# Cross-attention in a two-layer decoder: the exponential of a tile in one piece of sixteen heads, after the copy of the product with V

## The chip, the cores and the metric

One core of a Trainium2 chip runs the whole program in one launch. The metric is device time in microseconds (us) of one execution. Every engine (TensorE for matrix products, VectorE, ScalarE, GpSimd and SyncE, which starts transfers) runs its own list of instructions in order, and they meet at semaphores only.

## What is computed

Sixteen tiles of 128 rows by 128 features go through two layers, each a sequence mixer (layer 0 a scan, layer 1 a retention), a cross-attention and a feed-forward part, with a residual sum and a layer norm behind each. The change lies in the cross-attention, which both layers have. For layer 1 the reference is:

```python
qh = (q @ Wq.T + bq).reshape(B, SQ, 16, 8).transpose(0, 2, 1, 3)
kh = (k @ Wk.T + bk).reshape(B, SKV, 16, 8).transpose(0, 2, 1, 3)
vh = (v @ Wv.T + bv).reshape(B, SKV, 16, 8).transpose(0, 2, 1, 3)
attn = softmax(einsum('bhqd,bhkd->bhqk', qh, kh) * 8 ** -0.5, axis=-1)
out = einsum('bhqk,bhkd->bhqd', attn, vh)
x = layernorm(x + out.reshape(...) @ Wo.T + bo)
```

Queries come from the tile (128 rows), keys and values from a context of 120 rows. Layer 0 does the same with an additional mask over the keys.

## The kernel before

**Tiles and steps.** A tile has 16 heads of width 8. Its scores are 128 x 1920 numbers (16 heads by 120 keys), held as two halves of eight heads, 128 x 960 each. The work on the tiles is a software pipeline written by hand: each engine has a function `step(j, par)` for step t = 2j + par, in which it works on tile t + 2 (projections), t + 1 (scores, row maxima and exponential), t (transposing the probabilities and the product with V) and t - 1 (normalising, output projection, residual, layer norm). In the code u is 16 times the layer plus t. The first steps (-2 to 3 in layer 0) and the last ones are written out, those between run in a loop with two steps to a pass. Steps 14 and 15 are placed in the next part of the program: in layer 0 between the first instructions of the experts, in layer 1 between the first ones of the feed-forward part. At the start of layer 1 the steps -2 to 1 stand between the last ones of the retention, and behind step 1 TensorE and ScalarE prepare the weights of the feed-forward part (ScalarE's copies L974 to L980, which put them back from PSUM).

**One step on each engine, in its order.**

- TensorE: scores of tile t + 1 (L1645, in layer 0 with mask products L1650 and L1659); transposes of the inputs of t + 2 (L1686, L1687); sorting of the heads of t - 1 (L1694, needs ScalarE's copy L843 of that tile); transposes of the probabilities of tile t, 16 in four groups r = 0 to 3 of four heads (`probs_T`, L1672); projections of t + 2 (L1701 to L1703) between groups 1 and 2; L1709; the product with V of tile t (L1719, 16 small products, semaphore `a_pv`); output projection of t - 1 (L1724).
- VectorE: for each half of the scores of t + 1 the row maximum (L1176) and the subtraction (L1178, semaphore `a_sub`, which rises by one for each half); between the halves the normalising of t - 1 (L1192, L1196); then in layer 0 the mask; then residual and statistics of the layer norm of t - 1 (L1014, L1021, L1026), which wait for L1724; then the copy L1215.
- ScalarE: L818, four copies L809 of the transposed probabilities (behind the groups of L1672), L827 and L828 between them, L836, then the exponential of heads 0 to 7 of tile t + 1 (`probs(u + 1, ., 0)`), then the copy L843 of the product with V of tile t (waits for `a_pv`, releases `a_po`), then the exponential of heads 8 to 15 (`probs(u + 1, ., 1)`). The exponential is L801 in layer 0 (its scale comes from a column of SBUF, semaphore `a_esc`) and L803 in layer 1 (its scale is a constant). It raises `a_exp` by one for each half.
- GpSimd: the expanded keys (L489) and the rest of the layer norm.

TensorE's wait for the exponential stands in `probs_T`, once for each half:

```python
if r % 2 == 0:
    pe.wait_ge(a_exp, 2 * u + r // 2 + 1)
```

The functions that the change touches, and what calls them:

Of the kernel before, what the change touches and what calls it, by code (L numbers as in the profile page):

```python
# [17 lines left out]
ACT = mybir.ActivationFunctionType  # L18
# [3 lines left out]
NH, HD = 16, 8  # L22
# [20 lines left out]
def build(nc, a, out):  # L43
    ctx = ExitStack()
    with ctx:
# [3 lines left out]
        def sem(name):  # L49
            return ctx.enter_context(nc.semaphore(name))  # L50
# [44 lines left out]
        def carve(cols, dt=F32):  # L95

            v = arena[:, off[0]:off[0] + cols]
            off[0] += cols
            assert off[0] <= NT * E
            return v if dt == F32 else v.bitcast(dt)  # L100
# [42 lines left out]
        escale = carve(2).rearrange("p (b n) -> p b n", b=2)  # L143
# [6 lines left out]
        sc = carve(2 * NH * SK).rearrange("p (b h n) -> p b h n", b=2, h=NH)  # L150
# [82 lines left out]
        a_xs, a_xr, a_tr, a_xT, a_qkv, a_qk, a_v, a_kexp, a_mb, a_esc = (sem(f"a_{n}") for n in ("xs", "xr", "tr", "xT", "qkv", "qk", "v", "kexp", "mb", "esc"))  # L233
        a_s, a_max, a_sub, a_exp, a_pt, a_ptc, a_pv, a_po, a_sel = (sem(f"a_{n}") for n in ("s", "max", "sub", "exp", "pt", "ptc", "pv", "po", "sel"))
# [53 lines left out]
        def ok(t):  # L288
            return not isinstance(t, int) or 0 <= t < NT
# [9 lines left out]
        def num(x):  # L299
            return isinstance(x, int)  # L300
# [341 lines left out]
        def _(act):  # L642
            A = act.activation
# [148 lines left out]


            def attention(lay, ln0):
                def probs(u, par, hf):
                    act.wait_ge(a_sub, 2 * u + hf + 1)
                    v = sc[:, par, 8 * hf:8 * hf + 8, :]
                    if lay == 0:
                        if hf == 0:
                            act.wait_ge(a_esc, u + 1)  # L800
                        A(v, v, ACT.Exp, scale=escale[:, par, :]).then_inc(a_exp, 1)  # L801
                    else:
                        A(v, v, ACT.Exp, scale=HD ** -0.5).then_inc(a_exp, 1)  # L803

                def probsT(u, par, r):
                    act.wait_ge(a_pt, 4 * u + r + 1)
                    if r == 0 and not (num(u) and u < 2):
                        act.wait_ge(a_pv, u - 1)
                    act.copy(pT[0:SK, par, 4 * r:4 * r + 4, :], bank[0:SK, 6 + r % 2, :].rearrange("p (h n) -> p h n", h=4)).then_inc(a_ptc, 1)  # L809

                def step(j, par):
                    t = 2 * j + par
                    u = NT * lay + t
                    if ok(t + 2):
                        act.wait_ge(a_tr, u + 3)
                        if not (num(u) and u < 0):
                            act.wait_ge(a_qkv, u + 1)
                        act.copy(xT[:, par, 0:P + SK], bank[:, 0, 0:P + SK]).then_inc(a_xT, 1)  # L818
                    if ok(t):
                        probsT(u, par, 0)  # L820
                        probsT(u, par, 1)
                    if ok(t + 2):
                        act.wait_ge(a_qkv, u + 3)
                        if not (num(u) and u < 0):
                            act.wait_ge(a_s, 2 * u + 2)
                            act.wait_ge(a_kexp, u + 1)
                        A(qT[:, par, :], bank[:, 0, 0:P], ACT.Identity, bias=ab[:, lay, 0:1])  # L827
                        A(kT[:, par, :], bank[:, 0, P:P + SK], ACT.Identity, bias=ab[:, lay, 1:2]).then_inc(a_qk, 1)  # L828
                    if ok(t):
                        probsT(u, par, 2)  # L830
                        probsT(u, par, 3)
                    if ok(t - 1):
                        act.wait_ge(a_ot, u)
                        if not (num(u) and u < 3):
                            act.wait_ge(a_out, u - 2)
                        act.copy(oT[:, 1 - par, :], bank[:, 1, 0:D]).then_inc(a_otc, 1)  # L836
                    if ok(t + 1):
                        probs(u + 1, 1 - par, 0)
                    if ok(t):
                        act.wait_ge(a_pv, u + 1)  # L840
                        if not (num(u) and u < 2):
                            act.wait_ge(a_sel, u - 1)
                        act.copy(poT[:, par, :, :], bank[:, 6, :].rearrange("p (r n) -> p r n", r=4)).then_inc(a_po, 1)  # L843
                    if ok(t + 1):
                        probs(u + 1, 1 - par, 1)
                return step

            act.wait_ge(ld_attn, 16 * 12)
# [1206 lines left out]
```

## Time and profile before

| | us |
|---|---|
| median of 3 runs | 973.14 |
| lowest and highest run | 966.71, 979.87 |
| the profiled execution | 970.44 |
| its span in the profile | 968.5 |
| busy in the span: TensorE products | 811.9 (84%) |
| VectorE | 759.5 (78%) |
| ScalarE | 533.4 (55%) |
| GpSimd | 572.0 (59%) |

The span runs from the first to the last instruction of the profile; 1.9 us of the execution lie outside it. Rows of the timeline give the start in us from the span's start, the duration in us, the engine (PE is TensorE, PEld its loading of weights, DVE VectorE, ACT ScalarE), the line of the kernel, the operation, its output and inputs, their sizes, how many instructions in a row the line stands for, and in brackets how long the engine was idle before it and who ended that. Layer 0's cross-attention fills about 248 to 372 us, layer 1's about 796 to 940 us.

### The profile page before, as it was taken

What the parts mean: (1) busy time and instruction counts of PE and PEld (TensorE: products, weight loads), DVE (VectorE), ACT (ScalarE), POOL (GpSimd) and SP (SyncE); (2) the same over time, 40 slices, a digit from 0 to 9 for tenths busy, and PEclk for the clock granted to TensorE, in tenths of its full rate; (3) what the DMA queues carried; (4) which work ended last, traced back from release to release, by engine and by line L of the source; (5) the groups of instructions that cost most, each with busy time, mean ns of one, the idle gap of its engine ahead of it and who ended that gap; (6) DMA issues with size and microseconds to landing.
All of it is one profiled execution on the core that took longest, in us unless ns stands there. A gap on an engine that the chain in (4) does not pass through costs nothing.

```text
span 968.5 us, 15932 instructions
## 1 busy us (share of the span) xinstructions
PE 811.9 (84%) x5330; PEld 486.7 (50%) x5330; DVE 759.5 (78%) x1127; ACT 533.4 (55%) x1050; POOL 572.0 (59%) x518
## 2 busy tenths in 40 slices
PE   6948999998899994888878779999758877898987
PEld 2313343442567662222222238999546655676665
DVE  3754999999799973899999965998538878398925
ACT  2654867765488871767777643111212225388862
POOL 0325999994244443799999976775335532144424
PEclk9976999999999997899999979999969976799999
DMA  4300000000000000000000032011000000000001
GB/s 127 78 0 0 1 0 1 0 1 0 21 17 20 15 1 1 1 0 0 1 0 0 1 110 66 6 49 29 7 0 0 1 4 8 4 11 10 3 2 44
DMA packets 23346, 15.55 MB, mean 16 GB/s; under 512 B 9225, under 2 KB 19694, under 8 KB 23166
## 3 DMA queue, kind: packets, MB, share of 16 engines
q1 hardware_dynamic: 22862, 14.35, 5.5%
q8 instruction: 30, 0.49, 0.2%
q10 hardware_dynamic: 432, 0.53, 0.2%
q14 instruction: 22, 0.18, 0.1%
HBM read 13.81 MB, written 1.05 MB: 15 GB/s over the span
## 4 chain that ended last, share of the span: by engine, by line
PE 33%; DVE 27%; POOL 17%; issue 15%; ACT 5%; DMA 1%; DVEq 1%; ACTq 0%; POOLq 0%; SPq 0%
POOL slots L509 4%; POOL arena L514 4%; DVE arena L1103 4%; POOL spare L522 4%; DVE X L1033 3%; PE bank L1572 3%; PE bank L1672 3%; DVE slotsT L1103 3%; PE bank L1719 2%; DVE arena L1176 2%; POOL spare L526 2%; DVE spare L1103 2%; PE bank L1645 2%; DVE lnst L1021 2%; ACT arena L809 2%
## 5 line engine op out<-in xcount | busy, mean ns | idle before, releaser
L1176 DVE TENSOR_REDUCE arena<-bank 128x8 f32<-128x960 f32 x64 | 73.6, 1150 | 19.0 <-PE bank L1645 16.2
L439 POOL TENSOR_TENSOR arena<-slots,arena 128x2048 f32<-128x2048 f32 x16 | 72.1, 4527 | 27.2 <-ACT slots L759 13.8
L707 ACT ACTIVATE bank<-arena 128x508 f32<-128x508 f32 (+1 forms) x128 | 83.1, 685 | 9.1 <-DVE slotsT L1103 3.6
L1741 PE MATMUL bank<-phiT,xT 128*128 128x512 f32 x128 | 75.3, 672 | 9.7 <-DVE slots L1256 9.7
L809 ACT COPY arena<-bank 120x512 f32<-120x512 f32 x128 | 68.9, 592 | 18.2 <-PE bank L1672 18.0
L514 POOL TENSOR_TENSOR arena<-slotsT,mxp 128x2048 f32<-128x2048 f32 x16 | 72.4, 4525 | 8.3 <-DVE mxp L1245 8.0
L1178 DVE TENSOR_TENSOR arena<-bank,arena 128x960 f32<-128x960 f32 x64 | 74.1, 1157 | 2.2
L1103 DVE TENSOR_TENSOR_SCAN arena<-bank,arena 128x1024 f32<-128x1024 f32 x32 | 71.4, 2269 | 4.4 <-issue 3.8
L489 POOL TENSOR_TENSOR arena<-arena,hm 128x480 f32<-128x480 f32 x32 | 31.6, 988 | 72.8 <-ACT arena L828 72.8
L1672 PE MATMUL bank<-ident,arena 128*120 128x128 f32 x512 | 68.5, 278 | 1.3 <-ACT arena L809 1.3
L1767 PE MATMUL bank<-slots,X 128*128 128x512 f32 x128 | 62.3, 632 | 7.7 <-POOL slots L509 7.7
L1572 PE MATMUL bank<-arena,ident 128*128 128x512 f32 x128 | 63.7, 621 | 2.5 <-DVE arena L1103 2.5
L1672 PEld LDWEIGHTS bank<-ident,arena 128*120 128x120 f32 x512 | 59.5, 141 | 2.2 <-issue 2.2
L1850 PE MATMUL bank<-phiT,slotsT 128*128 128x128 f32 x512 | 59.8, 275 | 0.0
L409 POOL TENSOR_SCALAR lnve<-lnmv 128x1 f32<-128x1 f32 x32 | 7.1, 223 | 88.4 <-DVE lnmv L1026 88.4
L1850 PEld LDWEIGHTS bank<-phiT,slotsT 128*128 128x128 f32 x512 | 58.4, 192 | 0.0
L509 POOL TENSOR_TENSOR slots<-slots,rD 128x1728 f32<-128x1728 f32 x16 | 49.6, 3101 | 12.7 <-DVE rD L1264 12.7
L922 ACT COPY slotsT<-bank 128x512 f32<-128x512 f32 x32 | 17.2, 589 | 68.3 <-PE bank L1831 68.3
L759 ACT COPY slots<-bank 128x512 f32<-128x512 f32 x56 | 32.8, 586 | 39.1 <-PE bank L1562 35.7
L401 POOL TENSOR_SCALAR lnve<-lnmv 128x1 f32<-128x1 f32 (+2 forms) x41 | 15.3, 373 | 62.4 <-DVE lnmv L1026 62.4
L439 POOL TENSOR_TENSOR spare<-slots,arena 128x2048 f32<-128x2048 f32 x8 | 36.2, 4531 | 21.9 <-ACT slots L698 18.6
L1033 DVE TENSOR_SCALAR X<-lny,lnmv,lnrs 128x128 f32<-128x128 f32 (+1 forms) x48 | 43.6, 928 | 6.9 <-POOL lnrs L403 6.8
(267 smaller groups left out, 2182.1 us busy)
## 6 DMA issues: line engine op xcount, KB each, us to landing
rC<-in_ctx SPq DMA_DIRECT2D x32, 60.0 KB, 1.7
arena<-in_x SPq DMA_DIRECT2D x4, 256.0 KB, 2.8
arena<-in_c_decay SPq DMA_DIRECT2D x1, 1024.0 KB, 4.9
rC<-in_mask_Bx1xSxS_ik SPq DMA_DIRECT2D x16, 60.0 KB, 1.8
out<-X SPq DMA_DIRECT2D x3, 256.0 KB, 2.3
arena<-in_L_attn_W_in ACTq DMA_DIRECT2D x1, 256.0 KB, 3.7
arena<-in_L_attn_conv_w ACTq DMA_DIRECT2D x1, 256.0 KB, 4.4
arena<-in_L_ffn_W_fc SPq DMA_DIRECT2D x1, 256.0 KB, 2.7
```

What stands on the lines that cost most here:

```text
L439: pool.tensor_tensor(hb[(2 * q + c) % 4].rearrange("p (s n) -> p s n", s=4), Bb[:, q % 2, :].rearrange("p (s n) -> p s n", s=4), mid(dtx_a ...
L509: pool.tensor_tensor(v, v, bc(rD[:, t % 2, 0:NE - NA].unsqueeze(2), PS), ALU.mult).then_inc(e_Dn, 1)
L514: pool.tensor_tensor(EC[:, t, :].rearrange("p (n s) -> p n s", s=PS), lgc[:, t % 2, :].rearrange("p (n s) -> p n s", s=PS), mid(mxp[:, t % ...
L707: ins = A(bank[:, 2 * hf + i, :].rearrange("p (j n) -> p j n", j=GT)[:, :, 1:P], dt_all[:, c, ds(GW * g, GW)].rearrange("p (j n) -> p j n" ...
L809: act.copy(pT[0:SK, par, 4 * r:4 * r + 4, :], bank[0:SK, 6 + r % 2, :].rearrange("p (h n) -> p h n", h=4)).then_inc(a_ptc, 1)
L1103: dve.tensor_tensor_scan(h, bank[:, 2 * hf:2 * hf + 2, :].rearrange("p b n -> p (b n)"), h, 0.0, ALU.mult, ALU.add).then_inc(m_h, 1)
L1176: RED(m.rearrange("p b h n -> p b (h n)"), s, AX.X, ALU.max).then_inc(a_max, 1)
L1178: TT(sc[:, par, 8 * hf:8 * hf + 8, :].rearrange("p (b h) n -> p b h n", b=2), s, m.to_broadcast([P, 2, 4, SK]), ALU.subtract).then_inc(a_s ...
L1572: ins = MM(bank[:, 4 + c, :], I, hb[(2 * q + c) % 4][:, GW * n:GW * n + GW], start=False, stop=(q == 3 and n == 3))
L1672: ins = pe.transpose(bank[0:SK, 6 + r % 2, P * i:P * i + P], sc[:, par, 4 * r + i, :], I)
L1741: MM(bank[:, to, :], xT[:, t % 2, 0:P], phiT[:, 512 * i:512 * i + 512], start=True, stop=False)
L1850: ins = MM(bank[:, 6 + par, 0:D], slotsT[:, par, c, :], Yt[:, c, :], start=(c == 0), stop=(c == EC_N - 1))
```

## The change

ScalarE no longer does the exponential in two halves around the copy of the product with V. `probs` takes all sixteen heads of a tile at once, waits for both subtractions (`a_sub` at 2u + 2), and raises `a_exp` by two. It is called once, behind the copy. TensorE's waits in `probs_T` are unchanged, so both of them are now met by the end of the one instruction.

```diff
-                def probs(u, par, hf):
-                    act.wait_ge(a_sub, 2 * u + hf + 1)
-                    v = sc[:, par, 8 * hf:8 * hf + 8, :]
+                def probs(u, par):
+                    act.wait_ge(a_sub, 2 * u + 2)
+                    v = sc[:, par, :, :]
                     if lay == 0:
-                        if hf == 0:
-                            act.wait_ge(a_esc, u + 1)
-                        A(v, v, ACT.Exp, scale=escale[:, par, :]).then_inc(a_exp, 1)
+                        act.wait_ge(a_esc, u + 1)
+                        A(v, v, ACT.Exp, scale=escale[:, par, :]).then_inc(a_exp, 2)
                     else:
-                        A(v, v, ACT.Exp, scale=HD ** -0.5).then_inc(a_exp, 1)
+                        A(v, v, ACT.Exp, scale=HD ** -0.5).then_inc(a_exp, 2)
...
-                    if ok(t + 1):
-                        probs(u + 1, 1 - par, 0)
                     if ok(t):
                         act.wait_ge(a_pv, u + 1)
                         if not (num(u) and u < 2):
                             act.wait_ge(a_sel, u - 1)
                         act.copy(poT[:, par, :, :], bank[:, 6, :].rearrange("p (r n) -> p r n", r=4)).then_inc(a_po, 1)
                     if ok(t + 1):
-                        probs(u + 1, 1 - par, 1)
+                        probs(u + 1, 1 - par)
```

On ScalarE, in layer 0's step t = 1 (names: L818 copies the transposed inputs, L809 the transposed probabilities, L843 the product with V, L801 is the exponential), before:

```order
231 L818 COPY xT<-bank 128x248 [waits a_qkv,a_tr]
232 L809 COPY arena<-bank 120x512 [waits a_pt] x2
233 L827 ACTIVATE arena<-bank,ab 128x128 [waits a_kexp,a_s,a_qkv]
234 L828 ACTIVATE arena<-bank,ab 128x120
235 L809 COPY arena<-bank 120x512 [waits a_pt] x2
236 L836 COPY arena<-bank 128x128 [waits a_ot]
237 L801 ACTIVATE arena<-arena 128x960 [waits a_esc,a_sub]
238 L843 COPY arena<-bank 128x512 [waits a_pv]
239 L801 ACTIVATE arena<-arena 128x960 [waits a_sub]
240 L818 COPY xT<-bank 128x248 [waits a_qkv,a_tr]
```

The same step in the changed kernel, whose line numbers are one to three lower there:

```order
229 L817 COPY xT<-bank 128x248 [waits a_qkv,a_tr]
230 L808 COPY arena<-bank 120x512 [waits a_pt] x2
231 L826 ACTIVATE arena<-bank,ab 128x128 [waits a_kexp,a_s,a_qkv]
232 L827 ACTIVATE arena<-bank,ab 128x120
233 L808 COPY arena<-bank 120x512 [waits a_pt] x2
234 L835 COPY arena<-bank 128x128 [waits a_ot]
235 L840 COPY arena<-bank 128x512 [waits a_pv]
236 L800 ACTIVATE arena<-arena 128x1920 [waits a_esc,a_sub]
237 L817 COPY xT<-bank 128x248 [waits a_qkv,a_tr]
```

The first half has left its place ahead of the copy of the product with V, and the whole now stands between that copy and the next step's first one.

On ScalarE, at step t = 1 of layer 1, ahead of the copies of the feed-forward weights (L974 to L980), before:

```order
560 L809 COPY arena<-bank 120x512 [waits a_pt] x2
561 L836 COPY arena<-bank 128x128 [waits a_out,a_ot]
562 L803 ACTIVATE arena<-arena 128x960 [waits a_sub]
563 L843 COPY arena<-bank 128x512 [waits a_sel,a_pv]
564 L803 ACTIVATE arena<-arena 128x960 [waits a_sub]
565 L974 COPY arena<-bank 16x512 [waits f_wt]
566 L976 COPY arena<-bank 16x128 [waits f_wt]
```

And in the changed kernel:

```order
547 L808 COPY arena<-bank 120x512 [waits a_pt] x2
548 L835 COPY arena<-bank 128x128 [waits a_out,a_ot]
549 L840 COPY arena<-bank 128x512 [waits a_sel,a_pv]
550 L802 ACTIVATE arena<-arena 128x1920 [waits a_sub]
551 L971 COPY arena<-bank 16x512 [waits f_wt]
552 L973 COPY arena<-bank 16x128 [waits f_wt]
```

Here the first of the weight copies stands behind a whole exponential, where it stood behind half of one.

## Rows read from the trace of the kernel before

**Rows 1.** ScalarE by line and form: count, busy us, mean ns of one, idle before
```profile
L801 ACT ACTIVATE arena<-arena 128x960 f32<-128x960 f32 x32 | 36.3, 1133 | 1.8 <-DVE arena L1178 1.8
L803 ACT ACTIVATE arena<-arena 128x960 f32<-128x960 f32 x32 | 33.3, 1041 | 0.6 <-DVE arena L1178 0.5
L889 ACT ACTIVATE slots<-slots 128x2048 f32<-128x2048 f32 x16 | 30.6, 1911 | 2.8 <-DVE slots L1256 2.7
```

**Rows 2.** Timeline of one step in layer 0's loop
```profile
301.02 1.08 PE L1719 MATMUL bank<-arena 120*32 120x128 f32 x32
...
302.17 0.61 ACT L843 COPY arena<-bank 128x512 f32<-128x512 f32 x1
...
302.65 1.12 ACT L801 ACTIVATE arena<-arena 128x960 f32<-128x960 f32 x1
...
305.01 1.04 PE L1672 MATMUL bank<-ident,arena 128*120 128x128 f32 x8
...
308.03 1.08 PE L1719 MATMUL bank<-arena 120*32 120x128 f32 x32
```

**Rows 3.** Timeline of one step in layer 1, and a later residual sum
```profile
843.58 1.08 PE L1719 MATMUL bank<-arena 120*32 120x128 f32 x32 [0.34 <-ACT arena L809]
...
847.26 1.04 PE L1672 MATMUL bank<-ident,arena 128*120 128x128 f32 x8
...
851.77 0.29 DVE L1014 TENSOR_TENSOR lny<-bank,xr 128x128 f32<-128x128 f32 x1 [0.21 <-PE bank L1724]
```

**Rows 4.** Timeline of layer 0's first steps: product with V, next transposes
```profile
260.87 1.08 PE L1719 MATMUL bank<-arena 120*32 120x128 f32 x32
...
263.97 1.04 PE L1672 MATMUL bank<-ident,arena 128*120 128x128 f32 x8
...
266.98 1.08 PE L1719 MATMUL bank<-arena 120*32 120x128 f32 x32
...
270.52 1.04 PE L1672 MATMUL bank<-ident,arena 128*120 128x128 f32 x8
```

**Rows 5.** Timeline of layer 1's first steps, up to the feed-forward weights
```profile
817.60 1.01 ACT L803 ACTIVATE arena<-arena 128x960 f32<-128x960 f32 x1
...
818.72 1.04 PE L1672 MATMUL bank<-ident,arena 128*120 128x128 f32 x8
...
821.69 1.08 PE L1719 MATMUL bank<-arena 120*32 120x128 f32 x32 [0.29 <-ACT arena L809]
...
824.72 0.58 ACT L974 COPY arena<-bank 16x512 f32<-16x512 f32 x1 [0.23 <-PE bank L1938]
...
825.50 0.49 PE L1943 MATMUL bank<-ident,arena 128*128 128x128 f32 x2 [0.60 <-ACT arena L976]
```

**Rows 6.** Timeline of the end of layer 0's attention
```profile
357.36 1.12 ACT L801 ACTIVATE arena<-arena 128x960 f32<-128x960 f32 x1
...
358.35 0.28 ACT L857 COPY xT<-bank 128x128 f32<-128x128 f32 x1
...
358.69 0.33 PE L1737 MATMUL bank<-ident,X 128*128 128x128 f32 x1 [1.15 <-ACT xT L857]
```

**Rows 7.** Timeline of the end of layer 1's attention
```profile
916.52 1.08 PE L1719 MATMUL bank<-arena 120*32 120x128 f32 x32 [0.29 <-ACT arena L809]
...
919.46 1.04 PE L1672 MATMUL bank<-ident,arena 128*120 128x128 f32 x8
...
922.26 1.08 PE L1719 MATMUL bank<-arena 120*32 120x128 f32 x32
...
925.15 0.57 ACT L987 COPY arena<-bank 128x512 f32<-128x512 f32 x1
...
925.77 3.70 PE L1972 MATMUL bank<-arena 128*128 128x512 f32 x8 [1.57 <-ACT arena L987]
```

**Rows 8.** Transposes at the lower clock; 828 to 841 us, granted clock third from last
```profile
839.36 1.92 PE L1672 MATMUL bank<-ident,arena 128*120 128x128 f32 x8
...
828.00:841.00 13.00, 12.05 (x43) 8.34 (x43) 2.59 (x4) 2.00 (x4) 0.00 (x0) 0.51 0.02 5
```

## The prediction

> **What bounds the kernel now.** I read the page first: TensorE is busy 84% of the span, VectorE 78%, ScalarE 55%, so ScalarE's busy time as such is no bound, and merging two of its instructions is worth nothing unless they lie on a path. Then the chain of waits: through the attention it goes by TensorE and VectorE, with ScalarE in it for the copies L809 and, at the end of layer 1, for one exponential. Then the timeline of single steps, which decides. The reader is to follow one loop, the only one through the changed lines: product with V of tile t on TensorE (L1719), copy of it (L843), exponential of tile t + 1 (L801 or L803), transposes of its probabilities (L1672), next product with V.
>
> In layer 0's loop the product with V ends at 302.10 (301.02 + 1.08), the copy starts at 302.17, the second half at 302.65 and ends at 303.77, and the transposes that need it start at 305.01 [rows 2]. So the exponential has 1.24 us to spare, and the gap from the end of one product to the next transposes is 2.91. TensorE fills that gap with its own work: output projection, scores, masks, input transposes, sorting of heads. In layer 1 the product ends at 844.66, the transposes start at 847.26: a gap of 2.60 [rows 3]. Two places are tighter. At the start of layer 0 the gap is 2.02 (261.95 to 263.97), and one step later 2.46 (268.06 to 270.52) [rows 4]. In step 13 of layer 1, with no projections left, it is 1.86 (917.60 to 919.46) [rows 7].
>
> **What one exponential of 1920 costs.** No row shows it. The halves take 1.133 us in layer 0 and 1.041 in layer 1; a full 2048 in layer 1's form takes 1.911 [rows 1]. The slope between 960 and 2048 is (1.911 - 1.041) / 1088 = 0.80 ns a column, so 960 more columns cost 0.77 us: 1.90 in layer 0, 1.81 in layer 1. From above, two whole halves bound it: 2.27 and 2.08. From below, it can hardly be under the 960 columns' own 1.13 and 1.04. I take 1.90 and 1.81, by the row of 2048, which is nearest.
>
> **The new loop through ScalarE.** After the product with V: 0.07 us until the copy starts and 0.48 from its start to the exponential's [rows 2], then the exponential, then at most 0.11 until TensorE starts (818.61 to 818.72 in [rows 5]). Layer 0: 0.07 + 0.48 + 1.90 + 0.11 = 2.56. Layer 1: 2.47. These are floors for the gaps above. The copy itself comes no later than before: the half that ran ahead of it is gone from its path.
>
> **Part by part.**
> - Layer 0, loop: floor 2.56 against a gap of 2.91. The gap is shorter in every other step, but what counts is the whole loop: the transposes and the next product with V take 4.10 us (305.01 to 309.11), so through ScalarE it is 4.10 + 2.56 = 6.66, and a step is 7.01 long (301.02 to 308.03, [rows 2]). Nothing: VectorE's two maxima, two subtractions and small work hide it. It would be felt only if the loop through ScalarE grew past 7.01.
> - Layer 1, loop: 2.47 against 2.60. Nothing, with 0.13 to spare. That is thin, and here it would be felt: the residual sum on VectorE already waits for TensorE (0.21 us idle, [rows 3]). With the upper bound of the exponential the floor is 2.74, and each of some 13 steps costs 0.14: +1.8.
> - Queued behind the exponential on ScalarE is the next step's copy L818. It waits for TensorE's input transposes, which stand just ahead of the sorting of heads and of L1672 at 305.01; the new exponential, started at 302.65, ends at 304.55 [rows 2]. Hidden.
> - Layer 0, first steps: 2.56 - 2.02 = +0.54, then 2.56 - 2.46 = +0.10 in each of three written-out steps, +0.3. Both on the path, since VectorE and TensorE are equally tight there. Bounds: 0 if VectorE hides them, +2.0 with the exponential at 2.27.
> - Layer 0, end: the last exponential started at 357.36, and L857, for which TensorE waits 1.15 us, follows at 358.35 [rows 6]. The new one can start some 0.2 earlier, since its wait for the last subtraction remains, and runs 0.77 longer: +0.6. The step before it, without projections, loses 0 to 0.6 (the latter is layer 1's, below); I take 0.3. Together +0.9.
> - Layer 1, first steps: the exponential started at 817.60 ends at 819.41 instead of 818.61: +0.80, at once on the transposes. The product with V at 821.69 moves to 822.49 and ends at 823.57; copy at 823.64, exponential at 824.12, 1.81 long. Only behind it comes L974, the first of the weight copies, which ran at 824.72. The next instruction of ScalarE starts about 0.13 ahead of the recorded end of an exponential (357.36 + 1.12 = 358.48 against 358.35, [rows 6]), so 825.80: +1.1. Queued behind it are L976 and through it TensorE's L1943, which waits for ScalarE [rows 5], and then the weights' whole chain. All of it on the path. Bounds: +0.7 (half an exponential less) to +1.6.
> - Layer 1, end: 2.47 - 1.86 = +0.61 in step 13. Product with V of step 14 ends at 923.34 + 0.6 = 923.94, exponential at 924.49, next instruction at 924.49 + 1.81 - 0.13 = 926.17; that is L987, before at 925.15, for which TensorE waits 1.57 us [rows 7]: +1.0. Bounds: +0.6 to +1.6.
> - The first exponential of each layer waits for both subtractions instead of the first alone, and so ends 0.77 us later than the second half did. The transposes of tile 0 stand behind scores, masks and inputs of the next step in layer 0, and behind the retention's last steps in layer 1. Nothing.
>
> The Trainium skill, page "ScalarE: Activation LUTs", section "Rules for kernel authors", says to budget about 0.3 us for each ACTIVATE beside about 0.83 ns a column. The slope here agrees (0.80), and so does the fixed part (1.041 - 0.77 = 0.27). By that rule alone 32 instructions fewer would be worth some 9 us; whether they are is the rival below.
>
> **Sum.** Layer 0: 0.5 + 0.3 + 0.9 = 1.7. Layer 1: 1.1 + 1.0 = 2.1. Together +3.8 us, on the profiled execution's 970.44: 974.2. The median of the runs shown is 2.7 above that execution, on which the same sum gives 976.9. I say 976.
>
> **Rivals.**
> 1. *The wait takes over every step.* The exponential costs two whole halves, or the copy doesn't start earlier than now (it starts at 302.17, and in layer 1 some 0.2 later after its product than in layer 0). Then layer 1's floor is 2.7 and its 13 steps cost 0.1 to 0.15 each, +1.8, layer 0's stay hidden (4.10 + 2.93 = 7.03 against 7.01), and the ends cost 0.3 more at six places, +1.8: 974.2 + 3.6, with the median's offset about 980. For it: layer 1's margin of 0.13. Against it: the row of 2048.
> 2. *The fixed cost comes back.* If ScalarE were the bound, 32 x 0.27 = 8.7 us would be saved: 961.7, or 964 on the median. Against it: ScalarE is busy 55% of the span, and even ahead of L974 it waits 0.23 us for TensorE [rows 5].
> 3. *All hidden.* The ends vanish in waits of VectorE and GpSimd: 970.4, or 973 on the median. Against it: TensorE waits for ScalarE at three of the four places [rows 5 to 7].
> 4. *Slower by over 2%: the clock.* TensorE ran at half its clock (0.51 granted, 1.2 GHz) between 828 and 841 us, and eight transposes took 1.92 us in place of 1.04 [rows 3, 8]. A step has sixteen of them, +1.8, and by the same ratio its other products make about 3 us, an estimate. The steps' transposes now run at the full rate. If new waits ahead of the transposes let the clock fall in the loops, it decides from seven of the 28 steps on (21 us); eight cost 24: 1000. Against it: a gap that stays 2.5 to 2.9 us long and is filled with products.
>
> That the change doesn't do what it says is not likely: the order shows one instruction of 1920 columns in each step, behind the copy.
>
> **Numbers.** Forecast 0.57, rival 1 0.22, rival 2 0.05, rival 3 0.13, rival 4 0.03. The range for 8 in 10: rivals 1 and 3 give 973 to 980; the runs shown spread 6.5 us to either side of their median, so 967 to 985. Faster or slower by over 2% (19.5 us), about what a measurement of this kernel can tell from no change: 0.02 and 0.03; within 0.95.
>
> **What would show it.** Right: L800 and L802 of the changed kernel at 1.90 and 1.81 us; gaps from the product with V to the transposes of at least 2.47 to 2.56 everywhere, unchanged step lengths in both loops, and the shift between the two traces growing by about 0.8 and 0.9 us at the start and end of layer 0 and by 1.1 and 1.0 in layer 1. Wrong: an exponential over 2.0 us, a step of layer 1's loop longer than before, TensorE idle before L1672 in the loops, or a shift that is gone by the next stage.

## The result and the profile after

The changed kernel takes 979.06 us (median of 9 runs, 975.06 to 983.35), the kernel before 973.14 (9 runs): a ratio of 1.0073 with a 95% interval of 1.0045 to 1.0100, or +7.1 us (4.4 to 9.7). It is slower, clear of noise, and within the 2% that I called no change. The forecast was 976.0 with 967 to 985. Three single runs in a slower state of the chip (1128.1 and 1362.99 us of the kernel before, 982.31 us of the kernel `whole_inner` below) are left out of every comparison.

The profiled execution took 983.35 us (span 981.5); that is the slowest of the nine, so the two traces are compared place by place and not by their ends. ScalarE by line and form, of the changed kernel; it answers to [rows 1] (count, busy us, mean ns of one, idle before):

```profile
L800 ACT ACTIVATE arena<-arena 128x1920 f32<-128x1920 f32 x16 | 30.4, 1898 | 3.0 <-issue 3.0
L802 ACT ACTIVATE arena<-arena 128x1920 f32<-128x1920 f32 x16 | 28.9, 1807 | 1.4 <-DVE arena L1175 1.4
```

L800 and L802 are the exponentials of layer 0 and layer 1: 1.90 and 1.81 us, as worked out from the row of 2048 columns. The timeline of layer 0's first steps, which answers to [rows 4], and of one step of its loop, to [rows 2]:

```profile
260.55 1.08 PE L1716 MATMUL bank<-arena 120*32 120x128 f32 x32
...
262.17 1.90 ACT L800 ACTIVATE arena<-arena 128x1920 f32<-128x1920 f32 x1
...
264.13 1.09 PE L1669 MATMUL bank<-ident,arena 128*120 128x128 f32 x8 [0.31 <-ACT arena L800]
...
267.19 1.08 PE L1716 MATMUL bank<-arena 120*32 120x128 f32 x32
...
301.31 1.08 PE L1716 MATMUL bank<-arena 120*32 120x128 f32 x32
...
302.45 0.58 ACT L840 COPY arena<-bank 128x512 f32<-128x512 f32 x1 [0.86 <-PE bank L1716]
...
303.01 1.90 ACT L800 ACTIVATE arena<-arena 128x1920 f32<-128x1920 f32 x1
...
305.30 1.04 PE L1669 MATMUL bank<-ident,arena 128*120 128x128 f32 x8
```

In the first steps TensorE now names the exponential as what it waited for, and the gap from the product with V to the transposes is 2.50 (261.63 to 264.13) where it was 2.02. In the loop nothing is named: the product ends at 302.39, the transposes start at 305.30, the same gap of 2.91, with 0.39 us left behind the exponential. ScalarE, once busy with the first half here, waits 0.86 us for TensorE, and that costs nothing.

Layer 1's first steps, which answer to [rows 5], and a step of its loop, to [rows 3]:

```profile
828.67 1.81 ACT L802 ACTIVATE arena<-arena 128x1920 f32<-128x1920 f32 x1
...
830.53 1.09 PE L1669 MATMUL bank<-ident,arena 128*120 128x128 f32 x8 [0.58 <-ACT arena L802]
...
836.88 0.56 ACT L971 COPY arena<-bank 16x512 f32<-16x512 f32 x1
...
837.64 0.49 PE L1940 MATMUL bank<-ident,arena 128*128 128x128 f32 x2 [1.05 <-ACT arena L973]
...
855.63 1.08 PE L1716 MATMUL bank<-arena 120*32 120x128 f32 x32 [0.34 <-ACT arena L808]
...
857.26 1.81 ACT L802 ACTIVATE arena<-arena 128x1920 f32<-128x1920 f32 x1
...
859.33 1.04 PE L1669 MATMUL bank<-ident,arena 128*120 128x128 f32 x8
...
863.83 0.29 DVE L1011 TENSOR_TENSOR lny<-bank,xr 128x128 f32<-128x128 f32 x1 [0.21 <-PE bank L1721]
```

TensorE's wait ahead of the feed-forward weights grew from 0.60 to 1.05 us, on top of the 0.8 lost a step earlier. In the loop the transposes come 2.62 us after the product (856.71 to 859.33), against 2.60, and the wait of VectorE's residual sum is 0.21 as before.

The end of layer 0's attention, to [rows 6], with the experts' first products (L1738) behind it, and the end of layer 1's, to [rows 7]:

```profile
357.78 1.90 ACT L800 ACTIVATE arena<-arena 128x1920 f32<-128x1920 f32 x1
...
359.57 0.25 ACT L854 COPY xT<-bank 128x128 f32<-128x128 f32 x1
...
359.88 0.33 PE L1734 MATMUL bank<-ident,X 128*128 128x128 f32 x1 [2.02 <-ACT xT L854]
...
361.32 1.94 PE L1738 MATMUL bank<-phiT,xT 128*128 128x512 f32 x2
...
932.04 1.09 PE L1669 MATMUL bank<-ident,arena 128*120 128x128 f32 x8 [0.38 <-ACT arena L802]
...
936.47 1.81 ACT L802 ACTIVATE arena<-arena 128x1920 f32<-128x1920 f32 x1
...
938.18 0.58 ACT L984 COPY arena<-bank 128x512 f32<-128x512 f32 x1
...
938.81 1.55 PE L1969 MATMUL bank<-arena 128*128 128x512 f32 x3 [2.02 <-ACT arena L984]
```

TensorE waits 2.02 us at both ends, where it waited 1.15 and 1.57. One step earlier in layer 1, where there are no projections left, it waits 0.38 us for the exponential (932.04); before, no wait stood there (919.46 in [rows 7]).

The start of the same product with V in both traces, and how far the later one lies behind:

| place | before | change | shift |
|---|---|---|---|
| layer 0, step 0 (L1719) | 260.87 | 260.55 | -0.32 |
| step 1 | 266.98 | 267.19 | +0.21 |
| step 2 | 273.54 | 273.85 | +0.31 |
| steps 5 to 13, first and last | 293.98, 349.44 | 294.26, 349.76 | +0.28, +0.32 |
| step 14 | 355.50 | 356.16 | +0.66 |
| end wait, L1737 | 358.69 | 359.88 | +1.19 |
| step 15 | 364.75 | 367.53 | +2.78 |
| layer 1, step 0 | 815.98 | 827.05 | +11.07 |
| step 1 | 821.69 | 833.55 | +11.86 |
| feed-forward weights, L1943 | 825.50 | 837.64 | +12.14 |
| steps 2 to 13, first and last | 843.58, 916.52 | 855.63, 928.56 | +12.05, +12.04 |
| step 14 | 922.26 | 934.85 | +12.59 |
| end wait, L1972 | 925.77 | 938.81 | +13.04 |

The flat stretches are the two loops; the shift grows at four places. Two things stand out beside them: 1.6 us between L1737 and step 15, and 8.3 us between the attentions, in code that the change doesn't touch. The first is visible in the row of 361.32 above: two products of 512 columns took 1.94 us, where the kernel before has this row:

```profile
360.12 1.13 PE L1741 MATMUL bank<-phiT,xT 128*128 128x512 f32 x2
```

The windows of the two traces over 361 to 366 us, the changed kernel first (the granted clock, as a share of 2.4 GHz, is the third number from the end):

```profile
361.00:366.00 5.00, 4.81 (x17) 2.40 (x16) 0.55 (x2) 1.76 (x4) 0.00 (x0) 0.66 0.01 3
```

```profile
361.00:366.00 5.00, 4.45 (x57) 3.42 (x57) 0.55 (x2) 3.01 (x7) 0.00 (x0) 1.00 0.02 3
```

TensorE's clock was granted at 0.66 there, a mixture of 1.2 and 2.4 GHz, and at the full 2.4 GHz before the change. Whether that belongs to the change or to the run, one trace can't tell. Over all runs the mean granted clock is 0.918 for the change and 0.924 for the kernel before (its 81 runs recorded with the experiments).

### The profile page after: what moved, and what is told of

It is laid out like the page before. It is cut to its first block, busy times and chain, and to the rows that moved or that the text cites. A ratio compares the mean times of both kernels' runs of the same rounds, so it can differ in the third digit from the quotient of the medians.

```text
span 981.5 us, 15902 instructions
## 1 busy us (share of the span) xinstructions
PE 823.0 (84%) x5330; PEld 494.1 (50%) x5330; DVE 760.0 (77%) x1127; ACT 531.1 (54%) x1018; POOL 571.4 (58%) x518
## 3 DMA queue, kind: packets, MB, share of 16 engines
HBM read 13.81 MB, written 1.05 MB: 15 GB/s over the span
## 4 chain that ended last, share of the span: by engine, by line
PE 32%; DVE 28%; POOL 17%; issue 15%; ACT 6%; DMA 1%; DVEq 1%; ACTq 0%; POOLq 0%; SPq 0%
POOL slots L509 4%; DVE arena L1100 4%; POOL arena L514 4%; POOL spare L522 4%; DVE X L1030 3%; PE bank L1569 3%; PE bank L1669 3%; PE bank L1716 3%; DVE slotsT L1100 2%; DVE arena L1173 2%; DVE spare L1100 2%; POOL spare L526 2%; DVE lnst L1018 2%; PE bank L1847 2%; ACT arena L808 2%
## 5 line engine op out<-in xcount | busy, mean ns | idle before, releaser
L1738 PE MATMUL bank<-phiT,xT 128*128 128x512 f32 x128 | 76.3, 680 | 9.7 <-DVE slots L1253 9.7
L1847 PE MATMUL bank<-phiT,slotsT 128*128 128x128 f32 x512 | 61.9, 281 | 0.0
L1847 PEld LDWEIGHTS bank<-phiT,slotsT 128*128 128x128 f32 x512 | 60.7, 198 | 0.0
```

The costliest lines, as they stand in the source:

```text
L1738: MM(bank[:, to, :], xT[:, t % 2, 0:P], phiT[:, 512 * i:512 * i + 512], start=True, stop=False)
L1847: ins = MM(bank[:, 6 + par, 0:D], slotsT[:, par, c, :], Yt[:, c, :], start=(c == 0), stop=(c == EC_N - 1))
```

## The experiments

All times are compared with runs of the kernel before on the same chip. Two theories stood at the start. A: the length of the exponential on the path in the few steps where TensorE has little else to do. B: the move itself, a cost in each step.

### Both halves behind the copy

```diff
                     if ok(t + 1):
-                        probs(u + 1, 1 - par, 0)
...
                     if ok(t + 1):
+                        probs(u + 1, 1 - par, 0)
                         probs(u + 1, 1 - par, 1)
```

> The move without the merge: both halves of the exponential stand behind the copy of the product with V, as two instructions with a count each. Theory A (the cost of the change is the exponential's length on the path from the product with V to the next transposes, in the few steps where TensorE has little else to do): the transposes need the first half alone, so the floor of that gap is 0.06 + 0.48 + 1.13 + 0.06 = 1.73 us in layer 0 and 1.64 in layer 1, under every gap before (smallest 1.66 and 1.86). The early steps cost nothing. At the two ends and ahead of the feed-forward weights the next instruction of ScalarE comes later by 0.4 to 0.8 us each: +1.7 us in all over before. Theory B (the move itself is what costs, since ScalarE stands idle for 0.5 us in each step while it waits for the product with V): about the whole of the change's cost, +6 us.

Measured: 979.52 against 972.62 us, ratio 1.0067 (1.0043 to 1.0090): +6.5 us. As a number that is theory B's +6, and far from A's +1.7. The trace says otherwise of where it lies, and bears A out for the steps: the shift is flat from step 1 of layer 0 to step 14 (-2.02 to -1.97 us), and in step 13 of layer 1 the transposes (924.41) start before the second half ends (924.99). But at both ends the trace lost 3.4 and 2.2 us, where I had 0.4 to 0.8 each. The end of layer 1's attention in this kernel:

```profile
928.86 1.90 ACT L803 ACTIVATE arena<-arena 128x960 f32<-128x960 f32 x2
...
930.65 0.58 ACT L986 COPY arena<-bank 128x512 f32<-128x512 f32 x1
...
931.28 5.40 PE L1971 MATMUL bank<-arena 128*128 128x512 f32 x8 [2.12 <-ACT arena L986]
```

The wait grew by 0.55 us, from 1.57 to 2.12, which is inside the 0.4 to 0.8. Behind it the same eight products took 5.40 us instead of 3.70 [rows 7]. The granted clock of 928 to 940 us is 0.86 here and 1.00 before. So there was a third theory, A2: a longer wait of TensorE costs its own length, and then in many runs a lower clock behind it.

### The change in the inner steps alone, and in the outer steps alone

The diff is that of the inner steps alone; the other kernel has `whole = num(t) and t not in (2, 3, 12)`. In both, probs has a fourth argument n: it waits for a_sub at 2u + hf + n, covers 8n heads in one instruction, and raises a_exp by n, so that `probs(u + 1, 1 - par, 0, 2)` takes both halves at once.

```diff
+                    whole = not num(t) or t in (2, 3, 12)
-                    if ok(t + 1):
+                    if ok(t + 1) and not whole:
                         probs(u + 1, 1 - par, 0)
...
                     if ok(t + 1):
-                        probs(u + 1, 1 - par, 1)
+                        if whole:
+                            probs(u + 1, 1 - par, 0, 2)
+                        else:
+                            probs(u + 1, 1 - par, 1)
```

> The change in the loops and in steps 2, 3 and 12 alone (12 of 16 exponentials in layer 0, 11 or so in layer 1); the first and last steps keep the two halves around the copy. Theory A: no difference from before (within 0.5 us in the trace of the attention: every loop step 7.01 us a step in layer 0 and 6.57 and 6.72 in layer 1). Theory B and the rival of the prediction that each step pays: half of the cost or more, +3 to +6 us.

Measured: ratio 0.9988 (0.9962 to 1.0014), -1.2 us (-3.7 to +1.4). Eleven of the sixteen exponentials of each layer are merged and moved (the expectation had twelve in layer 0), and nothing is lost: the shift stays within 0.04 us from layer 0's step 5 to 14 (-1.38 to -1.34), and layer 1's loop keeps its +8.80 to 0.01. Theory B, which wanted at least +3, and the first rival of the prediction fall.

> The change in the first and last steps alone, the loops as before. Theory A: the whole cost of the change, +5 to +7 us over before, with the same shifts in the trace: about 0.6 at the first steps of layer 0, 0.3 and 1.2 at its end, 0.8 and 0.2 at the first steps of layer 1, 0.5 and 0.5 at its end. Theory B: half of it or less.

Measured: 979.52 us, ratio 1.0061 (1.0034 to 1.0089), +5.9 us. The outer steps carry the change's cost. In the trace: +0.53 and +0.09 at the start of layer 0, +0.34 in step 14, +0.80 and +0.24 at the start of layer 1, +0.55 in its step 14. The ends cost +3.1 and +2.1 in this trace, where I had 1.2 and 0.5: both with a lower clock behind waits of 2.03 and 2.02 us.

### The merge without the move

```diff
                     if ok(t + 1):
-                        probs(u + 1, 1 - par, 0)
+                        probs(u + 1, 1 - par, 0, 2)
...
-                    if ok(t + 1):
-                        probs(u + 1, 1 - par, 1)
```

> The merge without the move: one exponential of 1920 columns in the place of the first half, ahead of the copy of the product with V. It must wait for the second subtraction, and the copy, on which TensorE's sorting of heads waits, comes behind it. Theory A: the copy ends 0.06 + 1.67 + 0.61 us after the second subtraction, some 0.4 us behind the point where TensorE wants it in both loops; layer 1's 13 steps pay about 0.4 us each, layer 0's 0 to 0.4, so +6 to +12 us over before. If the place does not matter: the same as the change, +6.

Measured (6 runs): 985.33 us, ratio 1.0151 (1.0107 to 1.0196), +14.7 us, more than the +6 to +12 that I had allowed. The loops pay, as expected: the shift grows by about 0.25 us a step in layer 0 (-0.82 at step 1 to +2.39 at step 14) and by 0.34 in layer 1 (9.28 at step 2 to 12.71 at step 12, ten steps). A step of layer 1's loop in this kernel:

```profile
859.44 1.08 PE L1717 MATMUL bank<-arena 120*32 120x128 f32 x32 [0.20 <-ACT arena L809]
...
860.95 1.80 ACT L803 ACTIVATE arena<-arena 128x1920 f32<-128x1920 f32 x1 [0.91 <-DVE arena L1176]
...
862.66 0.57 ACT L843 COPY arena<-bank 128x512 f32<-128x512 f32 x1
...
863.35 0.65 PE L1692 MATMUL bank<-ident,arena 128*128 128x128 f32 x4 [0.50 <-ACT arena L843]
```

The exponential waits for the second subtraction (L1176 here), the copy waits for the exponential, and TensorE's sorting of heads (L1692) waits for the copy. So the place behind the copy is what makes the merge free in the loops: the product with V ends at 860.52, before the second subtraction at 860.85, and a copy that stands first can pass while ScalarE would wait. In this trace the steps up to step 14 lose 3.2 us in layer 0 and 4.6 from step 2 in layer 1, the first two steps of layer 1 lose 2.7, and the ends 3.6 and 0.9, behind waits of 2.29 and 2.43 us. The first steps and the ends were not in my sum.

### The change without one of its edges

The same switch as above, with `whole = not (num(t) and t == 14)`, which leaves the halves at the end, and with `whole = not (num(t) and t < 2)`, which leaves them at the start.

> The change everywhere but in step 14 of each layer, which keeps the two halves around the copy. So TensorE's wait for ScalarE's copies L857 and L987 at the end of each attention stays as before (1.15 and 1.57 us). Theory A2 (about half of the cost is the whole exponential ahead of these two copies: 1.2 and 0.5 us of wait each, and behind the longer wait TensorE's clock falls in most runs, which makes the first products of the next part 1 to 2 us longer): +2 to +3.5 us over before, against +6.5 of the change; the direct shifts that stay are 0.6 and 0.3 in layer 0, 0.8, 0.2 and 0.5 in layer 1. Rival (the clock has no part, and the direct shifts are all): the change costs 4.5, this 3.0. Rival 2 (the first steps carry it): no less than +5.

Measured: 975.32 us, ratio 1.0024 (1.0001 to 1.0046), +2.3 us, inside the range of A2. Taking the change back in one step of each layer removes 4.8 of its 7.1 us, where the rival, which counts direct shifts alone, had 1.5. By the two intervals that difference can be anything from 1.3 to 8.2 us, and the rival's +3.0 for this kernel lies inside the measured one: this run fits A2 better and doesn't exclude the rival. It excludes that the first steps carry the cost (+5).

> The change everywhere but in the steps -1, 0 and 1 of each layer, which keep the halves around the copy. The exponential ahead of the feed-forward weights is then the half again. Theory A2: the ends stay as they are in the change, +3.5 to +5 us over before; the shifts of 0.6 at the start of layer 0 and of 0.8 and 0.2 at the start of layer 1 are gone. Rival 2: +1 us or less.

Measured: 976.10 us, ratio 1.0040 (1.0014 to 1.0067), +3.9 us. By the medians' ratio the start is worth 3.2, but the intervals leave -0.5 to +6.9, so it is not clear of noise; the trace has 1.6 to 1.7 there. The two parts add up to 8.0 against 7.1, within their intervals.

### The wait at the ends made shorter

```diff
-                    if ok(t + 1):
+                    if ok(t + 1) and not (num(t) and t == NT - 2):
                         probs(u + 1, 1 - par, 1)
...
             copy_xT(0)
+            probs0(NT - 1, 1, 1)
             copy_A(0)
...
             copy_fx(0)
+            probs1(NT + NT - 1, 1, 1)
             gelu(0)
```

> Not the change but its opposite at the two ends: the kernel before, with the second half of the last tile's exponential moved behind ScalarE's copy L857 (layer 0) or L987 (layer 1), for which TensorE waits. The transposes that need that half come 3.5 and 4.9 us later in the trace of before, so they hide it. Theory A2: TensorE's waits of 1.15 and 1.57 us shrink by about 0.8 us each, and with a shorter wait the clock falls less often there: -1.6 to -4 us. Theory without the clock: -1.6. If the end is not on the path: 0.

Measured: 970.33 us, ratio 0.9980 (0.9957 to 1.0002), -1.9 us, near the -1.6 without the clock. The trace has both waits as predicted:

```profile
357.22 0.33 PE L1743 MATMUL bank<-ident,X 128*128 128x128 f32 x1 [0.35 <-ACT xT L861]
...
925.43 3.70 PE L1978 MATMUL bank<-arena 128*128 128x512 f32 x8 [0.68 <-ACT arena L992]
```

and the shifts at step 15 are -0.8 and -0.9 us. The same was done to the changed kernel, with its whole exponential:

> The change, with the last tile's whole exponential moved behind L857 and L987 as well. Theory A2: the end of both layers gets better than before by about 0.8 us each and keeps a full clock more often; left are the first steps (0.6 + 1.0) and the steps without projections (0.3 + 0.5): between -1 and +1.5 us against before, and 5 to 6 us under the change. Without the clock: +0.8, and 4 under the change.

Measured: 972.56 us, ratio 1.0008 (0.9982 to 1.0035). The change with this one instruction elsewhere costs nothing that can be measured (+0.8 us, -1.7 to +3.4); 6.3 us have gone, of which 1.7 is shorter waiting on TensorE at layer 0's end (2.02 to 0.36) and 1.35 at layer 1's (2.02 to 0.67). The time alone fits both theories; the 6.3 fits A2's 5 to 6 better than the 4 without the clock, within the intervals of both. The first steps' shifts are still there (+0.53 and +0.80).

### The wait at the ends made longer, with nothing else

The kernel before, with a copy of 768 columns into memory that nobody reads, ahead of `copy_xT(0)` and of `copy_fx(0)`:

```diff
+            act.copy(spare[:, 0:768], spare[:, 768:1536])
             copy_xT(0)
...
+            act.copy(spare[:, 0:768], spare[:, 768:1536])
             copy_fx(0)
```

> The kernel before, unchanged, with one more ScalarE copy of 768 columns (SBUF to SBUF, used by nobody, about 0.7 us from its start to the next one's) ahead of L857 and ahead of L987. It does nothing but lengthen TensorE's wait at the two ends from 1.15 and 1.57 to about 1.9 and 2.3 us. Theory A2 (a longer wait of TensorE at the ends costs its length, and the clock that falls behind it in most runs costs about as much again): +2.5 to +4.5 us over before, with a lower mean clock. Without the clock's part: +1.4. If the ends are hidden by what follows: 0.

Measured: 975.02 against 971.22 us, ratio 1.0040 (1.0020 to 1.0060), +3.9 us (1.9 to 5.8) for 0.73 us of waiting at each end. The interval leaves out the 1.4 of the theory without the clock. The trace, with the windows of 357 to 368 and 928 to 940 us:

```profile
357.57 0.33 PE L1739 MATMUL bank<-ident,X 128*128 128x128 f32 x1 [1.88 <-ACT xT L857]
...
359.34 2.08 PE L1743 MATMUL bank<-phiT,xT 128*128 128x512 f32 x2
...
931.29 5.40 PE L1974 MATMUL bank<-arena 128*128 128x512 f32 x8 [2.30 <-ACT arena L988]
```

```profile
357.00:368.00 11.00, 10.21 (x63) 6.06 (x64) 0.66 (x3) 4.88 (x11) 1.29 (x3) 0.69 0.01 1
...
928.00:940.00 12.00, 9.31 (x47) 5.47 (x39) 2.22 (x6) 9.26 (x15) 4.37 (x7) 0.86 0.00 1
```

No exponential was touched, and the picture of the change is here: waits about as long as its own, products at half the clock behind them, and 2.4 us more than the waits themselves, of which both places show their part. This is the one run that separates the clock from everything else that the change does.

The kernel with the late half ran once more, to narrow its interval:

> The same kernel as late_half, to bring its interval off no change: the second half of the last tile's exponential behind L857 and L987. Theory A2: the ratio to before is again 0.996 to 0.999, and both together exclude 1; the two waits of TensorE are 0.35 and 0.7 us again. If the first result was chance: a ratio over 1.

Measured: ratio 0.9990 (0.9971 to 1.0009). Over both, 24 runs have a mean of 970.90 us and 54 runs of the kernel before 972.06: -1.2 us, with a standard error of the difference of 0.5. Neither interval excludes no change by itself; both together do, narrowly (-2.2 to -0.2). The direct gain of 1.7 is in both traces (0.8 and 0.9 at the two ends). That the shorter waits also raise the clock is not borne out: the mean granted clock is 0.924 in the runs with them and in the runs without.

### The waits and the clock behind them in all traces

For each trace (the kernel before, the change, and the ten of the experiments) TensorE's wait at an end, and whether the products just behind it ran at the lower clock:

| kernel | end of layer 0: wait, lower clock | end of layer 1 |
|---|---|---|
| late_half, late_half_again, late_whole | 0.35, 0.36, 0.36: no | 0.68, 0.68, 0.67: no |
| before | 1.15: no | 1.57: no |
| whole_inner | 1.15: yes | 1.57: no |
| split_last | 1.48: no | 1.38: no |
| halves_behind | 1.87: yes | 2.12: yes |
| pause_ends | 1.88: yes | 2.30: yes |
| change | 2.02: yes | 2.02: no |
| whole_outer | 2.03: yes | 2.02: yes |
| split_first | 2.03: no | 2.02: yes |
| whole_ahead | 2.29: yes | 2.43: no |

Of the 12 waits of 1.6 us or less, one has a lower clock behind it; of the 12 of 1.87 or more, nine. It is not sure in either case, which is why one trace says little, and a mean over runs does.

The runs themselves give a second, rough reading. Among the 81 runs of the kernel before, a mean granted clock lower by 0.01 goes with 6.4 us more (correlation -0.87). By that slope, an estimate, the 6.9 us between the means of the change and of the kernel before are 4.1 of clock and 2.8 of something else; it gives 4.6 and 2.2 for the two halves behind the copy, 3.2 and 11.7 for the merge without the move, 1.4 and 1.9 for the added waits, and 0.2 and -0.1 for the inner steps. For the two split kernels it fits less well: 2.1 and 0.4, and 3.4 and 0.5, with more clock and less of the rest than their traces show. So it supports that the clock is about half of the change's cost, and doesn't fix the share.

## Why the prediction was right, and which term was missing

The measured time lies in the range, which was 18 us wide, and the mechanism of the exponential's path was right. The size was not: the forecast stood 2.9 us over the median before and its sum was 3.8, where the runs have 7.1 (4.4 to 9.7), so the cost came out about twice as large. The terms, one by one:

- *What one exponential costs.* Forecast 1.90 and 1.81 us; measured 1.898 and 1.807. The slope from the row of 2048 was the right neighbour; the upper bound (two whole halves) was far off. Rival 1 rested on it and is gone.
- *The loops, nothing.* Right, by the trace and by the kernel with the inner steps alone. The thin margin of layer 1 held: the handover to TensorE, where TensorE waits for it, is 0.05 us (830.48 to 830.53) instead of the 0.11 allowed, and in the loop 0.26 us are left behind the exponential (859.07 to 859.33).
- *Layer 0, first steps, +0.8.* Measured +0.53 and +0.10, then nothing: 0.6. The further written-out steps cost nothing.
- *Layer 0, end, +0.9.* From step 13 to TensorE's start behind the wait the shift went from 0.32 to 1.19: +0.87.
- *Layer 1, first steps, +1.1.* 11.07 to 12.14: +1.07. A tenth came back by step 2.
- *Layer 1, end, +1.0.* 12.04 to 13.04: +1.00.
- *The sum.* 3.8 forecast, 3.5 of direct shifts in the trace. The runs say 7.1 (4.4 to 9.7). The direction, the four places and their direct prices were right; what the sum left out is the clock. I had it as rival 4 only, in the loops, with a chance of 0.03. There it never fell (granted 1.00 from 265 to 350 and from 856 to 930 us of the changed kernel's trace). It falls behind the lengthened waits at the ends, and by the ratios makes them cost two to three times their length: 3.9 us (1.9 to 5.8) for 1.5 of waiting in the kernel that does nothing else, 4.8 (1.3 to 8.2) for the end steps of the change, with 1.9 of direct shifts. This was the fault of treating the clock as a thing of all or nothing: the trace of the kernel before has stretches at 0.50 behind TensorE's waits of 2.31 us (ahead of 394.28), 3.76 (555.58) and 3.96 (564.68), and full clock behind its many waits of 1.3, though also behind one of 2.43 (679.21). A term for waits that grow from 1.2 and 1.6 us to 2.0 could have been written from these.
- *Rival 2, the fixed cost comes back.* Wrong: the kernel with the inner steps alone has 22 instructions fewer, 5.9 us at this rival's price of 0.27, and gained 1.2 with at most 3.7 in its interval. By the Trainium skill, page "ScalarE: Activation LUTs", section "Rules for kernel authors", the budget for an ACTIVATE of 1920 columns is 1.89 us, an estimate. The durations agree (1.90 and 1.81), but that is ScalarE's time, and ScalarE waits for TensorE in the loop's step (0.86 us at 302.45).
- *Rival 3, all hidden.* Wrong: the trace keeps the direct shift of each of the four places, and the runs have the whole at 7.1 us, clear of 0. Of the parts, the ends are clear of noise in the runs (split_last against the change); the starts are not.

**What stays open.** The traces of the two kernels differ by 8.3 us between the attentions. From 410 to 566 us the shift is even (+4.96 to +5.00), so the loss lies in a few places around 365 to 408 and 566 to 700 us where TensorE works at the lower clock in one trace and not in the other. Most of this belongs to the run and not to the change: the trace of the kernel with the inner steps alone loses 9.3 us over the same stretch (+0.24 at step 15 to +9.58 at layer 1's step 0), and that kernel's runs are no slower than those of the kernel before. The medians over runs, not these traces, carry the 7.1. How the clock's part of it divides among the places is not shown. If the start of the layers is worth more than its 1.6 us in the trace, the clock at layer 0's start doesn't explain it: over 246 to 264 us it is 0.81 in the traces of the change, of the outer steps alone, of split_first and of late_half, and 0.91 in the eight others. Both groups hold kernels with the whole exponential in the first steps and kernels without it.

## What to carry to other kernels

In a software pipeline written by hand, price a longer instruction in the steps at the ends, where the other engines have run out of cover; a loop with slack says nothing of them. When ScalarE's last long instruction is not needed at once, put the short copy that feeds TensorE ahead of it: here that took the cost of the change away as far as can be measured, and 1.2 us (0.2 to 2.2) from the kernel before. When a wait of TensorE grows from 1 to 2 us and dense products follow, price it at more than its length: here 1.5 us of it cost 1.9 to 5.8.

## What the runs showed of the hardware

An exponential of 1920 columns takes 1.90 us with its scale from a column of SBUF and 1.81 with a constant, as if the form cost 0.09 us once for each instruction (for 960 columns it is 1.133 against 1.041, the same 0.09). A wait of 1.9 to 2.4 us of TensorE was followed by a granted clock of 1.2 GHz in nine of twelve cases, and one of up to 1.6 us in one of twelve; in four of these cases, all at layer 1's end, the first eight products of 512 columns took 5.3 to 5.4 us instead of 3.7.
